# Sorted experts on one core: the keys' transfers issued by ScalarE, with changes of order

## The chip, the core and the metric

The kernel runs on one core of a Trainium2 chip. The core has a matrix engine (TensorE, PE in the profile), a vector engine (VectorE, DVE), ScalarE (ACT), GpSimd (POOL) and SyncE (SP), which only issues transfers. Each engine works through its own list of instructions in order, and they meet by semaphores; matmul results go to eight PSUM banks. The metric is the device time of one execution in microseconds (us), lower is better.

## What is computed

Eight images of 192 channels and 32 x 32 points go through three layers, each with a residual: a convolution with linear attention on quantized values, causal attention with 6 heads, and a mixture of 4 experts of which each token takes the best 2. Cut to what matters:

```
x = x + conv(group_norm(x))            # xs=spike(gn(x)); q,k,v=spike(conv_bn(xs)); kv=k@v; a=spike(q@kv); conv_bn(a)
t = tokens(x)                          # 1024 tokens of 192 for an image
q, k, v = ln(t) @ Wq, ln(t) @ Wk, ln(t) @ Wv
t = t + softmax(causal(q @ k.T / sqrt(32))) @ v @ Wo + bo
p = softmax(ln(t) @ gate_w + gate_b); keep the best 2 of 4, renormalized
t = t + sum over the 2 kept e of  p[e] * (gelu(ln(t) @ w1[e] + b1[e]) @ w2[e] + b2[e])
```

## The kernel before, in words

**One image.** `front` makes the convolution layer, the norm, its turn to channels ("turn"), the products of q, k and v ("qk", "v"), and then the maxima of the scores ("maxima", 72 items, which need keys, heads and v). `attend` makes the exponentials and the products with v in 36 steps. A tail makes the output projection, the second norm and the gate with the routing.

**Sorted experts.** An image's tokens are scattered to the table `us` in DRAM, ordered by expert (`scatter`, 16 indirect transfers by GpSimd in four pairs of tiles, line 1282), in 11 blocks of 256 rows. For each block GpSimd fetches the weights of its expert (lines 1296 for `w1b` and 1305 for `w2b`, three buffers), SyncE loads the rows (`load_block`, line 553), TensorE turns them, and three units of two hidden chunks follow: ten products of the first layer (line 977), ScalarE's activation (L1185, L1192), twelve products of the second (line 998). Results go to the table `ys`, and GpSimd gathers them back (`gather`, 16 indirect transfers, line 1320) for the weighted sum.

**What sets the order.** `window(img)` is written once for every engine: it goes through the steps of the experts, one unit a step (33 for an image, 9 blocks of the image before and 2 of its own), and runs the next image's front beside it, as an `Aside`: a stage with the number `s` in `FRONT_AT` is due at step `paced(s)`, by the table `PACE`. Step 13 to 31 of `PACE` hold the products of kv, the attention of the convolution, the norm and the turn. Window 0 has only 6 units, since there are no experts yet; there TensorE multiplies without use (`idle_products`, line 697) where it would otherwise stand. The last window has some 42 steps and no front beside it.

**The keys.** `qk_all` holds the copies of the q and k products of two halves b (512 tokens) in three parts each; the attention needs them spread so that each head's 32 rows stand at their own place. The heads of q are spread by SyncE (lines 532 and 535); the keys are spread by GpSimd (`spread_keys`, lines 1252 and 1254: 12 transfers a half, 9 for the first half of image 0), at steps 18 and 20, after the scatter. ScalarE copies the qk products (line 1086) and those of v (line 1104) from PSUM; VectorE writes the low parts (line 1533).

**The weight pieces.** The experts' weights are split into a high and a low half once: a piece is loaded by SyncE into a stage buffer, ScalarE writes the high half (line 1212 at the start, 1129 in the attention of image 0), VectorE the low one (line 1720), and SyncE stores the record. `pieces` are done in the start, in two stage buffers, `later_pieces` in `attend(0)` at the steps `LATER_AT`, all in stage buffer 1.

## Time and profile before

| | |
|---|---|
| time, median of 3 runs | 1733.46 us (1732.64 to 1735.31) |
| profiled execution | 1735.78 us, its span 1734.0 us |
| granted clock of TensorE, mean | 0.942 of full speed |
| busy: TensorE, VectorE, ScalarE, GpSimd | 85%, 69%, 48%, 35% |
| chain that ended last | TensorE 48%, VectorE 25%, GpSimd 7%, ScalarE 6% |

The span is nearly the whole time: 1.8 us lie outside it. The busy shares say how full an engine is in the mean, the chain says who was waited for. The run falls into a start and the attention of image 0 (to about 175 us), a window with few experts (to about 355), six steady windows of some 195 us, and the last window with the final sum (from about 1528). A wait in brackets at a row is the idle time of that engine just before the row, with what ended it.

### The profile page before, as it was taken

The page shows a single profiled execution, that of the slowest core. Times are in us where ns is not written, and L with a number is a line of the kernel's source. Part 1 is how long each engine was busy: PE and PEld are TensorE (multiplying, and loading weights), DVE is VectorE, ACT ScalarE, POOL GpSimd, SP SyncE. Part 2 cuts the span into 40 slices and gives each one's busy share as a digit, 9 for nine tenths or more (in the row PEclk, how much of TensorE's full clock was granted, in tenths as well). Part 3 has the DMA queues.
Part 4 walks back from the last instruction along what each step waited for, and adds up shares of the span by engine and source line. Part 5 has one row for each costly group of instructions (what it writes and reads, how often), then busy time and mean ns, then how long its engine had stood idle before and what let it go on. Part 6 is the DMA issues. An engine that isn't in the chain of part 4 may idle for free.

```text
span 1734.0 us, 33013 instructions
## 1 busy us (share of the span) xinstructions
PE 1473.8 (85%) x12855; PEld 1047.7 (60%) x12855; DVE 1196.7 (69%) x2652; ACT 837.5 (48%) x1444; POOL 599.9 (35%) x677
## 2 busy tenths in 40 slices
PE   6689687998989898988989899998989898997792
PEld 3334344566755676566754677566755676576682
DVE  6476657677686768778687778777787768764352
ACT  3207212564546554564446544564546554564561
POOL 2300161024540273324540273314540273326523
PEclk9889788999999999999999999999999999998896
DMA  3315324134750556334741456334741456327672
GB/s 109 109 69 175 106 91 140 56 109 141 218 159 27 156 181 193 99 112 147 202 133 60 151 160 214 105 104 138 227 144 42 132 172 204 102 82 252 188 255 89
DMA packets 114861, 240.71 MB, mean 139 GB/s; under 512 B 17889, under 2 KB 75233, under 8 KB 113937
## 3 DMA queue, kind: packets, MB, share of 16 engines
q0 software_dynamic: 45120, 157.14, 28.5%
q1 hardware_dynamic: 68400, 79.55, 15.1%
q8 instruction: 102, 1.67, 0.4%
q10 hardware_dynamic: 1184, 1.91, 0.4%
q14 instruction: 55, 0.44, 0.1%
HBM read 168.59 MB, written 51.26 MB: 127 GB/s over the span
## 4 chain that ended last, share of the span: by engine, by line
PE 48%; DVE 25%; issue 8%; POOL 7%; ACT 6%; DMA 3%; SPq 2%; POOLq 0%; DVEq 0%; ACTq 0%
PE ps L977 9%; PE ps L941 9%; DVE mx L1541 8%; PE ps L998 7%; PE ps L684 4%; POOL us L1282 4%; PE ps L649 4%; DVE room L1829 3%; PE ps L834 3%; ACT room L1185 2%; PE ps L728 2%; PE ps L656 2%; DVE tmp L1458 2%; PE ps L697 2%; PE ps L861 1%
## 5 line engine op out<-in xcount | busy, mean ns | idle before, releaser
L1185 ACT ACTIVATE room<-ps,w1b 128x256 f32<-128x256 f32 x528 | 221.4, 471 | 340.2 <-PE ps L977 339.3
L977 PE MATMUL ps<-uhs,w1b 128*128 128x256 f16 x1584 | 326.3, 286 | 26.8 <-DMA w1b<-wrec,widx 16.6
L1829 DVE SCALAR_TENSOR_TENSOR room<-room 128x512 f16<-128x512 f32 x264 | 181.7, 689 | 202.3 <-ACT room L1192 199.8
L998 PE MATMUL ps<-w2b,room 128*128 128x192 f16 x3168 | 315.3, 251 | 4.7 <-issue 4.7
L1152 ACT ACTIVATE room<-ps 128x1024 f32<-128x1024 f32 (+3 forms) x288 | 224.4, 811 | 183.5 <-PE ps L688 138.6
L1541 DVE TENSOR_REDUCE mx<-ps 128x2 f32<-128x1024 f32 (+3 forms) x288 | 261.8, 950 | 56.3 <-PE ps L838 40.1
L998 PEld LDWEIGHTS ps<-w2b,room 128*128 128x128 f16 x3168 | 275.4, 100 | 29.6 <-issue 7.6
L977 PE MATMUL ps<-uls,w1b 128*128 128x256 f16 x1056 | 276.0, 286 | 0.0
L941 PE MATMUL ps<-room,v 128*64 128x512 f32 (+3 forms) x1152 | 232.4, 487 | 8.2 <-DVE o L1774 8.2
L1296 POOL DMA_INDIRECT w1b<-wrec,widx x88 | 86.7, 985 | 384.7 <-ACT room L1185 371.4
L834 PE MATMUL ps<-qk 96*128 96x512 f16 (+3 forms) x576 | 153.6, 336 | 60.8 <-DVE mx L1541 29.5
L977 PEld LDWEIGHTS ps<-uhs,w1b 128*128 128x128 f16 x1584 | 156.5, 102 | 69.0 <-issue 32.3
L1192 ACT ACTIVATE room<-room 128x512 f16<-128x512 f32 x264 | 166.4, 630 | 24.5 <-PE ps L998 0.4
L684 PE MATMUL ps<-qk 98*64 98x512 f16 (+3 forms) x1152 | 155.1, 330 | 11.5 <-DVE mx L1541 6.7
L1305 POOL DMA_INDIRECT w2b<-wrec,widx x88 | 86.8, 986 | 218.1 <-DVE y_sb L1810 206.2
L1282 POOL DMA_INDIRECT us<-u,slot x128 | 130.0, 1016 | 67.1 <-issue 36.5
L834 PEld LDWEIGHTS ps<-qk 96*128 96x128 f16 x576 | 53.6, 100 | 117.7 <-DVE mx L1541 65.5
L977 PEld LDWEIGHTS ps<-uls,w1b 128*128 128x128 f16 x1056 | 108.4, 103 | 17.7
L684 PEld LDWEIGHTS ps<-qk 98*64 98x64 f16 x1152 | 61.6, 109 | 94.8 <-issue 42.7
L1265 POOL TENSOR_TENSOR norm_pow<-norm_var,minus_half 128x4 f32<-128x4 f32 x16 | 16.6, 1036 | 264.1 <-DVE norm_var L1398 264.1
L941 PEld LDWEIGHTS ps<-room,v 128*64 128x64 f32 x1152 | 65.9, 137 | 40.1 <-DVE o L1774 12.6
L1135 ACT ACTIVATE uhs<-ps 128x512 f16<-128x512 f32 x88 | 51.8, 588 | 70.8 <-PE ps L917 70.6
(217 smaller groups left out, 2536.9 us busy)
## 6 DMA issues: line engine op xcount, KB each, us to landing
ub<-us SPq DMA_DIRECT2D x88, 256.0 KB, 3.1
ys<-y_sb SPq DMA_DIRECT2D x88, 192.0 KB, 2.2
xc<-x_ch SPq DMA_DIRECT2D x8, 768.0 KB, 6.1
qk<-qk_all SPq DMA_DIRECT2D x96, 64.0 KB
out<-acc SPq DMA_DIRECT2D x16, 384.0 KB, 3.1
qk<-qk_all POOLq DMA_DIRECT2D x93, 64.0 KB
us<-w2b POOLq DMA_DIRECT2D x2, 2816.0 KB, 19.2
t<-x_tok SPq DMA_DIRECT2D x7, 768.0 KB, 4.5
```

The lines of the kernel that those rows point to most:

```text
L684: mm = pe.matmul(ps[keys, bank, q0:QB], k4[:, h, kc * P + keys.start:kc * P + keys.stop], q4[:, h, b * QB + q0:(b + 1) * QB], start=True, ...
L834: mm = pe.matmul(ps[:, bank, 0:width], q4[0:3 * D, h, t * P:(t + 1) * P], k4[0:3 * D, h, half * QB:half * QB + width], start=True, stop=no ...
L941: mm = pe.matmul(ps[a * 2 * D:(a + 1) * 2 * D, bank, q0:QB], v32[:, kc * PAIRS + pair, a * D:(a + 2) * D], p32[j % N_P32][:, a, q0:QB], st ...
L977: mm = pe.matmul(ps[:, bank, c * BLK:(c + 1) * BLK], rec[:, part + col:part + col + P], a[:, half, :], start=(n == 0), stop=(n == 4))
L998: mm = pe.matmul(dst, hid[:, s, tok], rec[:, part + n * C:part + (n + 1) * C], start=(n == 0 and t == 0 and m == 0), stop=(n == HC - 1 and ...
L1152: act.activation(p32[j % N_P32][:, :, q0:QB], ps[:, bank:bank + 2, q0:QB], ACT.Exp, scale=scale).then_inc(e_done, 1)
L1185: ins = act.activation(h32[:, s, half], ps[:, w.bank[("unit", unit)], half], ACT.Gelu, scale=1 / (U_SCALE * W_SCALE), bias=bias1(g)[:, 2 * ...
L1192: act.activation(h_h[:, s, :], h32[:, s, :], ACT.Copy, scale=A_SCALE).then_inc(h_hi, 1)
L1282: nc.gpsimd.indirect_dma_start(us[img % 2], bass.IndirectOffsetOnAxis(ap=slot[:, img % 2, t, k:k + 1], axis=0), u[:, t, :], None).then_inc ...
L1305: nc.gpsimd.indirect_dma_start(w2b32[g % N_WB][:, :], None, wrec2, bass.IndirectOffsetOnAxis(ap=widx[:, img % 2, j:j + 1], axis=0)).then_i ...
L1541: V.tensor_reduce(mx[:, half, t, 2 * pair:2 * pair + 2], ps[:, bank:bank + 2, 0:width], AX.X, ALU.max)\
L1829: V.scalar_tensor_tensor(out=h_l[:, s, :], in0=h32[:, s, :], scalar=A_SCALE, in1=h_h[:, s, :], op0=ALU.mult, op1=ALU.subtract)\
```

## The change

Parts of the change: (1) `spread_keys` goes from GpSimd's program to ScalarE's: the first half is issued after the fourth qk copy, the second after the sixth. (2) Expert 1's two weight pieces go from the start into `attend(0)`; there are now six later pieces, at other steps, and the records are stored in other places of SyncE's order. (3) `PACE` has two more points. (4) SyncE loads the blocks of rows that come from the image of the window itself not before step `OWN_LOAD`; the first fetch of expert weights in image 0 is at the same step. (5) The scatter's last two quarters go to steps 17 and 22, in the last window all stand one step apart. (6) The gathers of the last window are put at four steps instead of one, and its weighted sums move by a step or two. (7) Fewer idle products in window 0: 8 halved to 4 where there were 28, all others halved. (8) GpSimd's power for the next front moves from step 15 to 16.

```diff
@@ -96,9 +96,9 @@
...
             "high": 25, "low": 25, "qk": 26, "qk_lo": 26, "v": 29, "maxima": 31}
-PIECE_AT = (10, 21.5, 21.5, 21.5, 29, 30.5)
-HIGH_AT = (8.5, 16, 16, 16, 25.5, 29)
-LATER_AT = (4, 12, 20, 28)
+PIECE_AT = (10, 21.5, 21.5, 21.5)
+HIGH_AT = (8.5, 16, 16, 16)
+LATER_AT = (2, 7, 13, 18, 23, 28)
 MOVED = 16 * 3
@@ -109,13 +109,15 @@
...
 LATE = 9
-PACE = ((0, 0), (3, 1.5), (12.5, 9.5), (26, 17), (31, 21.5), (47.5, 33.5), (60, 46))
+PACE = ((0, 0), (3, 1.5), (12.5, 9.4), (16, 11.4), (17.5, 13), (26, 18), (31, 22), (47.5, 33.5), (60, 46))
 COMBINE_AT = (4, 7, 11, 14)
-LAST_COMBINE_AT = (41, 43, 45, 47)
+LAST_COMBINE_AT = (40, 43, 46, 49)
 TURN_AT = 33
-SCATTER_AT = (13, 14, 16, 17)
-KEYS_AT = (18, 20)
+SCATTER_AT = (13, 14, 17, 22)
+LAST_SCATTER_AT = (13, 14, 15, 16)
 GATHER_AT = 32
+LAST_GATHER_AT = (34, 37, 40, 43)
+OWN_LOAD = 23
 
@@ -474,8 +476,8 @@
...
 
-        pieces = [("head", 0), ("tail", 0)] + [(kind, e) for e in range(2) for kind in ("in", "out")]
-        later_pieces = [(kind, e) for e in range(2, EXPERTS) for kind in ("in", "out")]
+        pieces = [("head", 0), ("tail", 0)] + [(kind, 0) for kind in ("in", "out")]
+        later_pieces = [(kind, e) for e in range(1, EXPERTS) for kind in ("in", "out")]
         n_first = 2
@@ -567,14 +569,16 @@
...
                 if img == 0:
-                    following.until(w.turn_step(0) - 8)
+                    following.until(OWN_LOAD)
                     load_block(0)
...
                     for g in w.blocks:
-                        if w.turn_step(g) == i and g + 2 < BLOCKS:
+                        own = g + 2 >= NBLK * img and img + 1 < B
+                        at_step = max(w.turn_step(g), OWN_LOAD) if own else w.turn_step(g)
+                        if at_step == i and g + 2 < BLOCKS:
                             load_block(g + 2)
@@ -613,14 +617,13 @@
...
             Aside(front(0)).finish()
-            store_record(0, 4)
-            store_record(1, 6)
+            store_record(0, len(pieces))
             rows_of_maxima(0, 1)
...
                 load_later(i)
-                if i == 2:
-                    store_record(2, len(pieces) + 2)
-            store_record(3, n_pieces)
+                if i % 2 == 0:
+                    store_record(i // 2, len(pieces) + i)
+            store_record(EXPERTS - 1, n_pieces)
             sp.dma_start(wrec2.rearrange("(e p) c -> p e c", p=P)[:, :, R_B2 // 2:REC2 // 2],
@@ -693,6 +696,7 @@
...
                     pe.wait_ge(gate_used, at(gate_used, 0, 1))
+                    n //= 2
                 for _ in range(n):
@@ -717,7 +721,7 @@
...
                         if img <= 1:
-                            idle_products(img, IDLE["q"])
+                            idle_products(img, IDLE["q"] if img == 0 else 8)
                         if not later:
@@ -1045,6 +1049,20 @@
...
 
+            def spread_keys(img, b):
+
+                tok = slice(b * QB, (b + 1) * QB)
+                act.wait_ge(qk_hi, at(qk_hi, img, QK_PARTS * (b + 1)))
+                act.wait_ge(qk_lo, at(qk_lo, img, QK_PARTS * (b + 1)))
+                for r in range(4 if img or b else 3):
+                    row = slice(D * r, D * r + D)
+                    for n, (q, k) in enumerate(ROWS):
+                        dst = slice(D * n, D * n + D)
+                        if r < 2:
+                            act.dma_start(k4[dst, r, tok], qk[row, k, 1, tok]).then_inc(keys_in[b], 16)
+                        else:
+                            act.dma_start(k4[dst, r:HEADS:2, tok], qk[row, k, 1:3, tok]).then_inc(keys_in[b], 16)
+
             def front(img, later):
@@ -1085,6 +1103,8 @@
...
                                    scale=A_SCALE / (U_SCALE * W_SCALE)).then_inc(qk_hi, 1)
+                    if i == QK_PARTS:
+                        spread_keys(img, 0)
                 if not later:
@@ -1094,6 +1114,7 @@
...
                         act.dma_start(k4[dst, 3:HEADS:2, 0:QB], qk[row, k, 1:3, 0:QB]).then_inc(heads_in[0], 16)
+                spread_keys(img, 1)
                 for t in range(0, NT, 2):
@@ -1125,7 +1146,8 @@
...
                 act.wait_ge(stage_in[1], 16 * (len(pieces) // 2 + i + 1))
-                act.wait_ge(rec_out[e % 2], 32)
+                if e >= 2:
+                    act.wait_ge(rec_out[e % 2], 32)
                 act.activation(piece_high(kind, e), stage[:, 1, 0:piece_columns(kind)], ACT.Copy, scale=W_SCALE)\
@@ -1239,21 +1261,6 @@
...
 
-            def spread_keys(img, b):
-
-                tok = slice(b * QB, (b + 1) * QB)
-                pool.wait_ge(qk_hi, at(qk_hi, img, QK_PARTS * (b + 1)))
-                pool.wait_ge(qk_lo, at(qk_lo, img, QK_PARTS * (b + 1)))
-                for r in range(4 if img or b else 3):
-                    row = slice(D * r, D * r + D)
-                    for n, (q, k) in enumerate(ROWS):
-                        dst = slice(D * n, D * n + D)
-                        if r < 2:
-                            pool.dma_start(k4[dst, r, tok], qk[row, k, 1, tok]).then_inc(keys_in[b], 16)
-                        else:
-                            pool.dma_start(k4[dst, r:HEADS:2, tok], qk[row, k, 1:3, tok])\
-                                .then_inc(keys_in[b], 16)
-
             def power_of_front(img):
@@ -1333,14 +1340,13 @@
...
                         gate_exp_of_block_1(img)
-                    if i == 15 and img + 1 < B:
+                    if i == 16 and img + 1 < B:
                         power_of_front(img + 1)
-                    if i in SCATTER_AT:
-                        n = 2 * SCATTER_AT.index(i)
+                    scatter_at = SCATTER_AT if img + 1 < B else LAST_SCATTER_AT
+                    if i in scatter_at:
+                        n = 2 * scatter_at.index(i)
                         scatter(img, (n, n + 1))
-                    if i in KEYS_AT and img + 1 < B:
-                        spread_keys(img + 1, KEYS_AT.index(i))
-                    if i == 20 and img == 0:
+                    if i == OWN_LOAD and img == 0:
                         for g in range(N_WB):
@@ -1351,7 +1357,9 @@
...
                             done = g + 1
-                    if i == GATHER_AT and img:
+                    if img == B - 1 and i in LAST_GATHER_AT:
+                        gather(img - 1, LAST_GATHER_AT.index(i))
+                    if i == GATHER_AT and 0 < img < B - 1:
                         for r in range(NT // 2):
@@ -1360,8 +1368,6 @@
...
             power_of_front(0)
-            spread_keys(0, 0)
-            spread_keys(0, 1)
             for img in range(B):
```

What it does to the order of the instructions, first on ScalarE, in a steady window, around the copies of qk and v. Before:

```order
424 L1086 ACTIVATE qk_all<-ps 128x512 x2
425 L1185 ACTIVATE room<-ps,w1b 128x256 x2
426 L1192 ACTIVATE room<-room 128x512
427 L1086 ACTIVATE qk_all<-ps 128x512
428 L1104 ACTIVATE v<-ps 128x6x2x32 x2
429 L1185 ACTIVATE room<-ps,w1b 128x256 x2
430 L1192 ACTIVATE room<-room 128x512
431 L1104 ACTIVATE v<-ps 128x6x2x32 x2
432 L1185 ACTIVATE room<-ps,w1b 128x256 x2
433 L1192 ACTIVATE room<-room 128x512
```

With the change (the lines of the kernel are moved: 1086 is 1104 now, 1104 is 1125, 1185 and 1192 are 1207 and 1214, and 1062 and 1064 issue the keys):

```order
445 L1104 ACTIVATE qk_all<-ps 128x512
446 L1062 DMA qk<-qk_all 32x512 x6
447 L1064 DMA qk<-qk_all 32x2x512 x6
448 L1104 ACTIVATE qk_all<-ps 128x512
449 L1207 ACTIVATE room<-ps,w1b 128x256 x2
450 L1214 ACTIVATE room<-room 128x512
451 L1104 ACTIVATE qk_all<-ps 128x512
452 L1062 DMA qk<-qk_all 32x512 x6
453 L1064 DMA qk<-qk_all 32x2x512 x6
454 L1125 ACTIVATE v<-ps 128x6x2x32 x2
455 L1207 ACTIVATE room<-ps,w1b 128x256 x2
456 L1214 ACTIVATE room<-room 128x512
```

Twelve transfers stand between the fourth and the fifth qk copy, and twelve between the sixth and the first copy of v.

On TensorE, in a steady window, around the products of kv (line 751 before, 755 now). Before:

```order
2822 L885 MATMUL ps<-chosen,ones 128x8
2823 L885 MATMUL ps<-chosen,ones 128x4
2824 L751 MATMUL ps<-room 96x96 x16
2825 L977 MATMUL ps<-uhs,w1b 128x256 x2
2826 L977 MATMUL ps<-uls,w1b 128x256
2827 L977 MATMUL ps<-uhs,w1b 128x256
```

With the change:

```order
2819 L889 MATMUL ps<-chosen,ones 128x4
2820 L981 MATMUL ps<-uhs,w1b 128x256 x2
2821 L981 MATMUL ps<-uls,w1b 128x256
2822 L981 MATMUL ps<-uhs,w1b 128x256
2823 L981 MATMUL ps<-uls,w1b 128x256
2824 L981 MATMUL ps<-uhs,w1b 128x256 x2
2825 L981 MATMUL ps<-uls,w1b 128x256
2826 L981 MATMUL ps<-uhs,w1b 128x256
2827 L981 MATMUL ps<-uls,w1b 128x256
2828 L755 MATMUL ps<-room 96x96 x16
2829 L1002 MATMUL ps<-w2b,room 128x192 x12
```

The ten products of an expert unit stood behind the products of kv and stand ahead of them now. In the same way, one more unit stands ahead of the turn (line 656 before).

On GpSimd, in the last window, around the gathers. Before:

```order
269 L1296 DMA w1b<-wrec,widx 128x1158
270 L1305 DMA w2b<-wrec,widx 128x1344
271 L1320 DMA yg<-ys,slot 128x192 x8
272 L1320 DMA tmp<-ys,slot 128x192 x8
273 L1296 DMA w1b<-wrec,widx 128x1158
274 L1305 DMA w2b<-wrec,widx 128x1344
275 L1296 DMA w1b<-wrec,widx 128x1158
276 L1305 DMA w2b<-wrec,widx 128x1344
```

With the change:

```order
245 L1303 DMA w1b<-wrec,widx 128x1158
246 L1312 DMA w2b<-wrec,widx 128x1344
247 L1327 DMA yg<-ys,slot 128x192 x4
248 L1303 DMA w1b<-wrec,widx 128x1158
249 L1312 DMA w2b<-wrec,widx 128x1344
250 L1327 DMA yg<-ys,slot 128x192 x4
251 L1303 DMA w1b<-wrec,widx 128x1158
252 L1312 DMA w2b<-wrec,widx 128x1344
253 L1327 DMA tmp<-ys,slot 128x192 x4
254 L1303 DMA w1b<-wrec,widx 128x1158
255 L1312 DMA w2b<-wrec,widx 128x1344
256 L1327 DMA tmp<-ys,slot 128x192 x4
```

The sixteen gathers stood in one block behind the weight fetches of a block of experts; now four stand between two pairs of fetches.

## Rows read from the trace of the kernel before

**Rows 1.** Page, part 1: busy us (share of span) xinstructions.
```profile
PE 1473.8 (85%) x12855; PEld 1047.7 (60%) x12855; DVE 1196.7 (69%) x2652; ACT 837.5 (48%) x1444; POOL 599.9 (35%) x677
```

**Rows 2.** Page, part 4: shares of the chain by engine.
```profile
PE 48%; DVE 25%; issue 8%; POOL 7%; ACT 6%; DMA 3%; SPq 2%; POOLq 0%; DVEq 0%; ACTq 0%
```

**Rows 3.** Busy time by window; clock, DMA share, GB/s at the end.
```profile
core 0: us, PE busy (x) PEld busy (x) DVE busy (x) ACT busy (x) POOL busy (x), PEclk, DMA share, GB/s
575.00:770.00 195.00, 174.89 (x1578) 126.95 (x1577) 146.37 (x329) 103.26 (x180) 74.11 (x84) 0.96 0.46 143
1528.00:1734.00 206.00, 148.07 (x1445) 134.20 (x1443) 87.81 (x192) 99.80 (x201) 84.20 (x84) 0.86 0.55 181
```

**Rows 4.** Timeline: start us, us, engine, line, op, out<-in [idle <-releaser]; ScalarE.
```profile
72.00 0.62 ACTq L1095 DMA_DIRECT2D qk<-qk_all  x1
...
75.99 1.64 ACT L1104 ACTIVATE v<-ps 128x384 f32<-128x384 f32 x4 [3.46 <-PE ps L649]
```

**Rows 5.** Timeline of GpSimd, a steady window: six key transfers.
```profile
636.03 3.07 POOL L1252 DMA_DIRECT2D qk<-qk_all  x6 [1.18 <-DVE qk_all L1533]
```

**Rows 6.** Timeline of ScalarE and VectorE, a steady window, qk copies.
```profile
638.17 1.18 ACT L1086 ACTIVATE qk_all<-ps 128x512 f16<-128x512 f32 x2
639.85 0.84 ACT L1185 ACTIVATE room<-ps,w1b 128x256 f32<-128x256 f32 x2 [0.49 <-PE ps L977]
640.78 0.63 ACT L1192 ACTIVATE room<-room 128x512 f16<-128x512 f32 x1
...
642.12 0.68 DVE L1533 SCALAR_TENSOR_TENSOR qk_all<-ps,qk_all 128x512 f16<-128x512 f32 x1
```

**Rows 7.** Timeline of TensorE, same window: v products, first maximum.
```profile
642.86 0.26 PE L649 MATMUL ps<-win_h,ah 128*128 128x192 f16 x1 [0.16 <-DVE qk_all L1533]
...
648.52 0.22 PE L834 MATMUL ps<-qk 96*128 96x128 f16 x1
```

**Rows 8.** Two short stretches by window; PEclk is the granted clock.
```profile
624.00:628.00 4.00, 3.89 (x24) 3.75 (x25) 3.96 (x10) 1.02 (x1) 3.09 (x4) 0.59 0.85 297
1645.00:1656.00 11.00, 7.55 (x43) 5.73 (x44) 1.16 (x2) 2.39 (x6) 3.81 (x5) 0.52 0.91 325
```

**Rows 9.** Timeline of TensorE, steady window: waits for VectorE.
```profile
603.79 1.20 PE L751 MATMUL ps<-room 128*96 128x96 f16 x16 [3.30 <-DVE room L1460]
...
624.11 1.22 PE L656 MATMUL ps<-kst,room 128*128 128x128 f32 x7 [2.45 <-DVE room L1416]
```

**Rows 10.** Timeline at the start of the kernel, VectorE and TensorE.
```profile
56.22 1.93 DVE L1720 SCALAR_TENSOR_TENSOR w1b<-room,w1b 128x768 f16<-128x768 f32 x2 [4.37 <-ACT w1b L1212]
...
60.41 1.97 PE L656 MATMUL ps<-kst,room 128*128 128x128 f32 x8 [7.31 <-DVE room L1416]
...
88.99 0.29 PE L834 MATMUL ps<-qk 96*128 96x128 f16 x1 [11.73 <-DMA qk<-qk_all]
```

**Rows 11.** Loads of late weight pieces (line L612), issue to landing.
```profile
DMA to landing us min/median/max: 3.7/5.4/8.1
```

**Rows 12.** Timeline of SyncE's queue and ScalarE, attention of image 0.
```profile
133.49 1.17 SPq L542 DMA_DIRECT2D qk<-mrow  x2
...
132.70 1.48 ACT L1129 ACTIVATE w1b<-room 128x1536 f16<-128x1536 f32 x1
...
166.79 1.16 ACT L1129 ACTIVATE w2b<-room 128x1152 f16<-128x1152 f32 x1 [0.25 <-DMA room<-w_exp]
...
174.60 0.38 ACT L1152 ACTIVATE room<-ps 128x256 f32<-128x256 f32 x1 [0.50 <-PE ps L688]
```

**Rows 13.** Timeline of TensorE, window 0: idle products, first maximum.
```profile
197.15 8.32 PE L697 MATMUL ps<-win_h 128*128 128x512 f16 x28
...
258.81 0.23 PE L834 MATMUL ps<-qk 96*128 96x128 f16 x1 [3.22 <-DMA qk<-qk_all]
```

**Rows 14.** Timeline of GpSimd, last window: first gather, weight load.
```profile
1622.16 0.95 POOL L1320 DMA_INDIRECT yg<-ys,slot  x1 [2.10 <-DMA ys<-y_sb]
...
1642.87 0.94 POOL L1296 DMA_INDIRECT w1b<-wrec,widx  x1 [0.31 <-issue]
```

**Rows 15.** Timeline of TensorE, last window: waits for weights.
```profile
1584.30 0.38 PE L977 MATMUL ps<-uhs,w1b 128*128 128x256 f16 x2 [1.76 <-DMA w1b<-wrec,widx]
...
1647.46 0.58 PE L977 MATMUL ps<-uhs,w1b 128*128 128x256 f16 x2 [12.52 <-DMA w1b<-wrec,widx]
```

## The prediction

> **What bounds the kernel now.** I read the shares of the page first: TensorE is busy 85% of the span and no other engine is above 69% [rows 1]. The chain that ended last runs through TensorE for 48% and VectorE for 25% [rows 2], so the kernel is bound by TensorE wherever it isn't waiting for somebody. Then the busy time by image: a steady window of 195 us has 174.9 us of TensorE work, 146.4 of VectorE, 103.3 of ScalarE and 74.1 of GpSimd [rows 3]. Of the five engines GpSimd is thus the one with most room, and an engine with room costs nothing unless somebody waits for it. The last window (206 us) has only 148.1 us of TensorE [rows 3]: there is something to win there. So I looked, stage by stage, for what TensorE waits for, and what the moved instructions do to the engines that it waits for.
>
> **1. The keys go from GpSimd to ScalarE.** This is the largest term. One half of the keys is 12 transfers. What ScalarE pays to issue one is seen at the start of the kernel, where it issues six by itself: the first begins at 72.00 and the next instruction, a copy of v, begins at 75.99 [rows 4], right behind the sixth: 3.99/6 = 0.66 us by the distance, 0.62 by the first row itself. I take 0.63, so 12 cost 7.55 us, in which ScalarE copies nothing. GpSimd pays 3.07 for six [rows 5], so the price is nearly the same; what differs is who waits for the payer. GpSimd's 12.4 us per image lie in a window where it is idle for 120 us, and TensorE has no wait for the keys in a steady window: that cover makes the removal worth nothing. On ScalarE they stand between the copies that free TensorE's banks.
>
> I walk one steady window, in the clock of the profile. In the program of the change ScalarE does: fourth qk copy, 12 transfers, fifth qk copy, one expert unit, sixth qk copy, 12 transfers, two copies of v. Its fourth copy now begins at 638.17 [rows 6]; the wait ahead of the transfers is for copies and low parts that are done by then. The walk, with copies of 0.60, a unit of 0.84 + 0.63 and a low part of VectorE of 0.68 [rows 6]:
> - transfers of the first half: 638.4 to 646.0; fifth copy to 646.6; expert unit to 648.1; sixth copy to 648.7, its low part to 649.4;
> - transfers of the second half: 649.4 to 657.0; the first v copies to 658.1; a unit, the turned tokens and the other two v copies to 661.2.
>
> TensorE begins the products of v before 642 now, and the only wait among them is 0.16 us for a low part [rows 7]. It needs the banks of the fifth copy, so it waits until 646.6 + 0.7 = 647.3: a stall of some 5.7 us. The first item of the maxima needs the copies of v and stands until 658.1, the second until 661.2. Now TensorE has both items and the expert rows behind them done at 650.42 (the items begin at 648.52 [rows 7], 1.9 us of other work included); with the change it has the same work done at 661.3. That is **+10.9 us** for one image. Nothing later gives it back: TensorE is the busy engine, and the maxima behind it go at VectorE's pace. Bounds: 5.7 us (only the first stall counts), and 10.9 plus what a colder clock adds. As for that, in the 4 us from 624 on, behind the wait of 2.45 us, the granted clock is 0.59 [rows 8], thus near 1.2 GHz for most of them: 4 x 0.41 = 1.6 us of work lost. Two such periods would add 3.3.
>
> What the row and the Trainium skill say of the same thing: by "DMA: Bandwidth & Descriptors", section "Issuing engines are not separate DMA queues", spreading the starts over engines saves only the sequencer's time, which is usually small against the transfer. Were it small here, 12 starts would cost next to nothing; that is a rival below.
>
> **2. The pace of the next image's front.** The table moves stages between steps 13 and 31 later by half a step to one. By the order of instructions one expert unit now stands ahead of the products of kv, and one ahead of the turn of the normed tokens, where TensorE now waits 3.30 and 2.45 us for VectorE [rows 9]. A unit is ten products of 0.11 us, 1.1 us: both waits shrink by about that, and no more, since VectorE is busy without a break ahead of the first and waits for GpSimd's power ahead of the second. Gain 1.9 us for an image, bounds 0 and 5.75 + 3 (both waits and the half clock behind them). The power moves from step 15 to 16 and now stands behind a pair of weight loads (1.0 + 1.0 us and 0.3 between), which may give back 1 us; it is in the bounds.
>
> Six windows (images 2 to 7 in front): 6 x (10.9 - 1.9) = **+54 us**; bounds 6 x 2 = 12 and 6 x 13 = 78.
>
> **3. The start and the attention of image 0.** Two weight pieces of expert 1 leave the start. There VectorE waits 4.37 us for one of them, then spends 1.93 on it, and TensorE waits 7.31 us for the turn [rows 10]: 6.3 us come free. Later TensorE waits 11.73 us for the keys and heads of the first maximum at 88.99 [rows 10], since SyncE's queue issued its heads behind a load; now the heads are issued earlier, but ScalarE issues 9 + 6 + 12 transfers ahead of the copies of v, 27 x 0.63 = 17 us. I get 83.4 for the first maximum, so 5.6 us are kept.
> They are lost again in the attention. Four pieces become six, in one buffer: load, high half on ScalarE, low half on VectorE, next load. A load takes 5.4 us in the middle and 8.1 at most [rows 11]; with 1.48 or 1.16 for the high half, 1.93 or 1.36 for the low half and about 0.6 between, a round takes 9.2 us in the mean and 12 at worst. The slots are now 5 or 6 steps apart, and a step is 48 us / 36 = 1.3 us (from about 127 to 175), so 6.6 to 8 us. Today they are 8 steps apart and the last one waits 0.25 us [rows 12]. ScalarE sets the pace there and stands for every late piece: from the second load, which SyncE issues behind the rows of the maxima at 133.5 to 134.7 [rows 12], the last high half ends at 178 (loads of 5.4) to 190 (of 8.1), less the 5.6 of the start, and then some 8 steps, 10.5 us, follow. The end goes from 175.0 [rows 12] to between 181 and 191. The stores of records, which lengthen loads, are beside some of them: I take 183, so **+8 us**, bounds 0 and +16.
>
> **4. Window 0.** 28 idle products of 8.32 us keep TensorE's clock while the input, ready within the first microsecond of them, waits [rows 13]; now 4 stand there: -5. The other idle products are halved; where they ended with the input (the turn) it becomes a plain wait, and the clock can fall: +1. The keys of image 1 come late: the first maximum at 258.81 [rows 13] waits for v copies behind 24 starts, to about 267: +6 to +8. Net **+2 us**, bounds -6 and +7.
>
> **5. The last window.** 16 gathers of 1.25 us stand in one block from 1622.16, and the weight load behind them starts at 1642.87 [rows 14]; TensorE waits 12.52 us for it [rows 15], and from 1645 to 1656 its granted clock is 0.52 [rows 8]. Now four gathers stand between pairs of loads: 5.0 + 2.5 us of GpSimd in a block of about 6.7 us, with three buffers of lead. The wait and its cold start, 12.5 + 4 us, go. Against it the scatter's third quarter stands ahead of the load that TensorE waits 1.76 us for at 1584.30 [rows 15]: four scatters of 1.28, 5.1 us later, of which the wait for the next load, due at the same time as before, takes back part: +1.5. Net **-15 us**, bounds -18 and -8.
>
> **Sum.** 54 + 8 + 2 - 15 = +49 us on the profiled execution of 1735.78, so 1784.8. That execution is 2.3 us above the median of 1733.46: against the median, **1782**. The own blocks' loads that SyncE holds until step 23, and the scatter's last quarter at step 22, I take as nothing: the own blocks' turn comes after step 27, and a load lands in 3 us.
>
> **Rivals.**
> - Only one of the two stalls counts (chance 0.18). For it: the copies of v need no more than that their banks are read, and TensorE may find expert work between. Against it: ScalarE also does that expert work. Then 6 x (5.7 - 1.9) = 23, and 23 + 8 + 2 - 15 = +18: 1751.
> - The start of a transfer costs ScalarE little in the steady state, and the rest wins (0.11): this is the other side. Place: the two blocks of 12. Below 0.3 us a start the first block (3.6 us) fits into ScalarE's idle time ahead of its fifth copy, and beyond that point every window gains. Then -1.9 x 6 = -11, +6 at the start, -4 in window 0, -15 at the end: -24, so 1709. Against it stand the rows of ScalarE itself [rows 4]. The Trainium skill's rule named above is this rival.
> - The new waits also cost clock, and knock on to the attention (0.08): one cold period of 1.7 us or more in each window, 10 to 20 us above the sum: 1797.
> - The change of the pace and the last window just pay for a half-sized stall (0.03): no change.
>
> **How the numbers follow.** The sum's own case has 0.60, from 1765 to 1797. The range 1742 to 1812 takes in the first rival and the third, and leaves out the second and the extremes. This kernel's measurement can tell about 0.2% (3.5 us) from no change. Slower 0.85, within it 0.04, faster 0.11.
>
> **What would show it.** In the profile after: rows of ScalarE's queue, twelve in a row of about 0.63 us, twice an image, with no ScalarE work within; TensorE idle about 5.7 us ahead of a v product and twice about 3 ahead of the first maxima, released by ScalarE; a period of about 203 us for an image, from the 194 to 195 that one of them takes now [rows 3]; a TensorE wait of 3.3 that becomes 2. ScalarE waits for pieces in the attention of image 0. In the last window no wait above 3 us for weights. I am wrong if the starts on ScalarE are far shorter, if the period stays at 194, or if the first load behind the gathers is still late.

## The result, and the profile after

The changed kernel takes 1784.53 us (median of 3 runs, 1784.52 to 1792.63) against 1733.46 before: 1.031 times the time before, 95% interval [1.026, 1.035]. The forecast was 1782. The profiled execution took 1784.53 us, its span is 1782.7 us and the mean granted clock 0.943, as before (0.942). The page's busy times, chain by engine and by line, to be set beside [rows 1, 2]:

```profile
PE 1460.2 (82%) x12787; PEld 1039.8 (58%) x12787; DVE 1195.8 (67%) x2652; ACT 833.7 (47%) x1444; POOL 509.6 (29%) x488
...
PE 42%; DVE 27%; ACT 8%; ACTq 7%; issue 7%; POOL 6%; DMA 2%; SPq 0%; POOLq 0%; DVEq 0%
DVE mx L1547 9%; PE ps L945 9%; PE ps L981 8%; PE ps L1002 6%; PE ps L687 5%; POOL us L1289 4%; ACTq L1064 4%; ACTq L1062 3%; DVE room L1835 2%; PE ps L838 2%; ACT room L1207 2%; PE ps L652 2%; DVE tmp L1464 2%; PE ps L732 2%; PE ps L865 1%
```

By these busy times, which leave out ScalarE's issuing of transfers, no engine has more to do than before (TensorE 1473.8 before, VectorE 1196.7), yet the span is 48.7 us longer: TensorE waits more. New in the chain is "ACTq", ScalarE's issuing of transfers, with 7% of the span (125 us) where it had 0%, by its lines 1062 and 1064, the keys.

TensorE's waits by what ended them (engine and line that waited, engine and line waited for: us in total, times, longest):

```profile
PE ps L652 <- DVE qk_all L1539: 45.8, 14, 7.9
PE ps L838 <- ACT v L1125: 37.1, 15, 4.3
...
PE ps L659 <- DVE room L1422: 16.1, 9, 3.7
...
PE ps L755 <- DVE room L1466: 13.0, 8, 2.8
...
PE ps L981 <- DMA w1b<-wrec,widx: 6.4, 1, 6.4
```

The first two are new: 45.8 us at the products of v, for the low part of a qk copy, and 37.1 us at the maxima, for the copies of v. The waits that the pace was to shrink are smaller: 13.0 for eight at the products of kv (23.3 before) and 16.1 at the turn (22.3 before). The wait for weights is 6.4 us once, where the longest was 12.5 [rows 15].

A steady window of the change, ScalarE first. These rows answer to [rows 6]:

```profile
653.39 0.58 ACT L1104 ACTIVATE qk_all<-ps 128x512 f16<-128x512 f32 x1
653.66 3.18 ACTq L1062 DMA_DIRECT2D qk<-qk_all  x5
656.87 4.08 ACTq L1064 DMA_DIRECT2D qk<-qk_all  x6
661.00 0.60 ACT L1104 ACTIVATE qk_all<-ps 128x512 f16<-128x512 f32 x1 [7.04 <-issue]
...
664.35 3.81 ACTq L1062 DMA_DIRECT2D qk<-qk_all  x6
668.18 5.14 ACTq L1064 DMA_DIRECT2D qk<-qk_all  x6
673.42 0.87 ACT L1125 ACTIVATE v<-ps 128x384 f32<-128x384 f32 x2 [9.89 <-issue]
```

The first block of twelve runs from 653.06 to 660.9, the second from 664.35 to 673.3, and ScalarE's next copies have idle times of 7.04 and 9.89 us before them that nothing released ("issue"). TensorE in the same stretch, answering to [rows 7]:

```profile
662.38 0.34 PE L652 MATMUL ps<-win_h,ah 128*128 128x192 f16 x1 [5.18 <-DVE qk_all L1539]
...
674.44 0.22 PE L838 MATMUL ps<-qk 96*128 96x128 f16 x1 [3.08 <-ACT v L1125]
...
677.05 0.29 PE L838 MATMUL ps<-qk 96*128 96x128 f16 x1 [2.22 <-ACT v L1125]
```

5.18 us at the banks, then 3.08 and 2.22 for the copies of v: the three stalls of the walk (5.7, and two of about 3), in the places where it put them. It is so in each of the six steady windows: 5.0 to 5.5 us at the banks, then 1.6 to 4.0 and 2.2 us for the copies of v.

Cut at the last product with v of an image's attention, the span falls into four parts:

| part | before, us | after, us | difference | forecast |
|---|---|---|---|---|
| start and attention of image 0 | 174.4 | 184.7 | +10.3 | +8 |
| window 0 | 180.7 | 179.1 | -1.6 | +2 |
| six steady windows | 1170.6 (195.1 each) | 1229.4 (204.9 each) | +58.8 (+9.8 each) | +54 (+9.0) |
| last window | 208.3 | 189.5 | -18.8 | -15 |
| sum | 1734.0 | 1782.7 | +48.7 | +49 |

### The profile page after: what moved, and what is told of

Its sections match the earlier page's. It is cut to its first block, busy times and chain, and to the rows that moved or that the text cites. A ratio compares the mean times of both kernels' runs of the same rounds, so it can differ in the third digit from the quotient of the medians.

```text
span 1782.7 us, 32880 instructions
## 1 busy us (share of the span) xinstructions
PE 1460.2 (82%) x12787; PEld 1039.8 (58%) x12787; DVE 1195.8 (67%) x2652; ACT 833.7 (47%) x1444; POOL 509.6 (29%) x488
## 4 chain that ended last, share of the span: by engine, by line
PE 42%; DVE 27%; ACT 8%; ACTq 7%; issue 7%; POOL 6%; DMA 2%; SPq 0%; POOLq 0%; DVEq 0%
DVE mx L1547 9%; PE ps L945 9%; PE ps L981 8%; PE ps L1002 6%; PE ps L687 5%; POOL us L1289 4%; ACTq L1064 4%; ACTq L1062 3%; DVE room L1835 2%; PE ps L838 2%; ACT room L1207 2%; PE ps L652 2%; DVE tmp L1464 2%; PE ps L732 2%; PE ps L865 1%
## 5 line engine op out<-in xcount | busy, mean ns | idle before, releaser
L981 PE MATMUL ps<-uhs,w1b 128*128 128x256 f16 x1584 | 313.8, 279 | 26.3 <-DVE uls L1748 10.4
L1002 PE MATMUL ps<-w2b,room 128*128 128x192 f16 x3168 | 311.2, 249 | 3.3 <-issue 3.3
L981 PE MATMUL ps<-uls,w1b 128*128 128x256 f16 x1056 | 267.1, 279 | 0.0
L945 PE MATMUL ps<-room,v 128*64 128x512 f32 (+3 forms) x1152 | 236.6, 495 | 7.4 <-DVE o L1780 7.4
L838 PE MATMUL ps<-qk 96*128 96x512 f16 (+3 forms) x576 | 157.1, 339 | 82.6 <-ACT v L1125 37.1
L842 PE MATMUL ps<-mask_qk,identb 128*128 128x128 bf16 x384 | 81.3, 231 | 0.0
```

The costliest lines, as they stand in the source:

```text
L838: mm = pe.matmul(ps[:, bank, 0:width], q4[0:3 * D, h, t * P:(t + 1) * P], k4[0:3 * D, h, half * QB:half * QB + width], start=True, stop=no ...
L945: mm = pe.matmul(ps[a * 2 * D:(a + 1) * 2 * D, bank, q0:QB], v32[:, kc * PAIRS + pair, a * D:(a + 2) * D], p32[j % N_P32][:, a, q0:QB], st ...
L981: mm = pe.matmul(ps[:, bank, c * BLK:(c + 1) * BLK], rec[:, part + col:part + col + P], a[:, half, :], start=(n == 0), stop=(n == 4))
L1002: mm = pe.matmul(dst, hid[:, s, tok], rec[:, part + n * C:part + (n + 1) * C], start=(n == 0 and t == 0 and m == 0), stop=(n == HC - 1 and ...
```

## The experiments

The kernel before took 1731 to 1732 us in the three sets of runs below; a ratio is to it. "Period" is the mean of the six steady windows, cut as above, from the profiled execution. That of the kernel before took 1735.78, some 4 us above these medians. The code of the steady windows is the same in the kernel before, in e7 and in e9, and their periods are 195.1, 194.5 and 194.3: a difference below about 1 us in a period says nothing.

**e1: the keys back on GpSimd, all else as changed.**

```diff
-                    if i == QK_PARTS:
-                        spread_keys(img, 0)
...
-                spread_keys(img, 1)
+                    if i in KEYS_AT and img + 1 < B:
+                        spread_keys(img + 1, KEYS_AT.index(i))
```

> The changed kernel with the keys' transfers back on GpSimd at steps 18 and 20, all else as changed. Theory (ScalarE's starts stall the banks and the v copies): the period of a steady image falls from 204.9 to about 193, six times 11.5 us, and window 0 loses another 8 us: 1784.5 - 77 = about 1707. Rival (the longer period comes from the moved scatter, pace or loads, and the starts only fill idle time): it stays above 1760.

Measured: 1762.53 us, ratio 1.017 [1.015, 1.020]. The start and window 0 gained as foreseen (their end is at 344.3, from 363.8), but the period only went from 204.9 to 204.4, where 193 was expected: the median lies at the rival's number (above 1760). TensorE's waits show why, below with one such wait and what GpSimd and SyncE did ahead of it:

```profile
PE ps L922 <- DMA ub<-us: 42.6, 7, 8.2
```

```profile
624.50 1.23 POOL L1288 DMA_INDIRECT us<-u,slot  x1 [0.30 <-issue]
634.13 3.05 POOL L1258 DMA_DIRECT2D qk<-qk_all  x6 [8.40 <-DVE qk_all L1542]
...
645.96 3.20 POOL L1260 DMA_DIRECT2D qk<-qk_all  x6
...
655.97 0.97 POOL L1288 DMA_INDIRECT us<-u,slot  x1 [0.30 <-issue]
...
659.83 0.88 SPq L556 DMA_DIRECT2D ub<-us  x2
...
666.65 1.09 PE L922 MATMUL ps<-kst,ub 128*128 128x128 f32 x4 [8.20 <-DMA ub<-us]
```

The stalls of the keys are gone and a new one stands there: seven waits of 42.6 us in all for the rows of an own block. The scatter's last quarter, moved to step 22, now stands behind 24 key transfers, ends at 656.9, the rows' load follows at 659.83 and TensorE waits 8.20 us at 666.65. In the changed kernel the same quarter ends at 671.7, the load is issued at 675.78 and TensorE turns the rows at 687.74 without a wait. GpSimd has no keys ahead of the quarter there, and TensorE comes later because it stood still for ScalarE; the runs don't separate the two. So undoing one part of a change had shown another part's cost, not its own.

**e2: the kernel before, with only the keys on ScalarE.** The edit is the reverse of e1's, made on the kernel before.

> The kernel before with only the keys' transfers moved to ScalarE. Theory: each steady image is 12 to 12.5 us longer (there is no gain of the pace to set against it) and window 0 about 9: 1733.5 + 74 + 9 = about 1816. Rival (the cost needs the other changes): below 1750.

Measured: 1821.78 us, ratio 1.051 [1.049, 1.053]; the period is 208.4, so 13.3 us for an image; start and attention +3.2, window 0 +7.2, last window the same. The stalls are those of the changed kernel:

```profile
671.71 0.34 PE L651 MATMUL ps<-win_h,ah 128*128 128x192 f16 x1 [5.48 <-DVE qk_all L1534]
...
683.68 0.26 PE L836 MATMUL ps<-qk 96*128 96x128 f16 x1 [2.90 <-ACT v L1123]
...
685.80 0.29 PE L836 MATMUL ps<-qk 96*128 96x128 f16 x1 [1.54 <-ACT v L1123]
```

The keys alone do more than the whole change: 90 us of the medians, against 51. The view by stretches of time tells more. Its rows are the six steady windows of the kernel before, of e2 and of the changed kernel; the second number is their length, then come the busy times of TensorE (products and weight loads), VectorE, ScalarE and GpSimd, and the granted clock is third from the end:

```profile
355.10:1525.70 1170.60, 1048.32 (x9444) 760.47 (x9440) 875.61 (x1962) 617.33 (x1075) 442.41 (x498) 0.97 0.46 142
365.50:1616.00 1250.50, 1064.36 (x9444) 772.48 (x9440) 875.07 (x1963) 613.21 (x1075) 368.49 (x354) 0.95 0.44 133
363.80:1593.20 1229.40, 1046.17 (x9445) 756.56 (x9442) 874.49 (x1963) 614.20 (x1075) 372.59 (x354) 0.97 0.44 135
```

In e2 the same 9444 products take TensorE 16.0 us longer, at a granted clock of 0.95 in place of 0.97. So of the 13.3 us for an image 10.6 are waiting and 2.7 are slower products. In the changed kernel the products take no longer than before.

**e3: the changed kernel, with the second half's starts behind the copies of v.**

```diff
-                spread_keys(img, 1)
+                if img == 0:
+                    spread_keys(img, 1)
                 for t in range(0, NT, 2):
...
+                if img:
+                    spread_keys(img, 1)
```

> The changed kernel, with the 12 starts of the second half behind the four copies of v (images 1 to 7) instead of ahead of them. Theory A (any block of 9 us on ScalarE's list stops TensorE, since the expert units need ScalarE every 5 us): the waits for v of 3.1 and 2.2 us turn into waits of the units, and only some 2 us an image come back: about 1772. Theory B (only the copies of v are waited for): 5.3 us an image go, 1784.5 - 32 = about 1752.

Measured: 1796.72 us, ratio 1.038 [1.035, 1.040]: 12 us worse than the changed kernel, where both theories had it better. TensorE:

```profile
667.38 0.34 PE L653 MATMUL ps<-win_h,ah 128*128 128x192 f16 x1 [5.36 <-DVE qk_all L1543]
...
678.49 0.23 PE L839 MATMUL ps<-qk 96*128 96x128 f16 x1 [1.22 <-ACT v L1127]
...
688.43 0.40 PE L839 MATMUL ps<-qk 96*128 96x256 f16 x1 [5.46 <-DVE mx L1551]
...
687.08 0.69 DVE L1839 SCALAR_TENSOR_TENSOR room<-room 128x512 f16<-128x512 f32 x1 [6.41 <-ACT room L1218]
```

The wait at the copies of v fell to 1.22 us, but 5.46 us came at a maximum, for VectorE, which itself stood 6.41 us for ScalarE's part of an expert unit, with the reductions of the maxima queued behind that. The period is 207.1. Theory A has the mechanism, the wait that moves to the expert units, but it expected a gain of 12 us and it became a loss of 12. Neither of the two places that were tried for the second block of twelve was free. Starts put in one or two at a time, between the copies and the units, were not tried.

**e4: as e1, and the pieces of expert 1 back in the start.**

```diff
-PIECE_AT = (10, 21.5, 21.5, 21.5)
-LATER_AT = (2, 7, 13, 18, 23, 28)
+PIECE_AT = (10, 21.5, 21.5, 21.5, 29, 30.5)
+LATER_AT = (4, 12, 20, 28)
...
```

> As e1, and the weight pieces of expert 1 back in the start. Theory (six pieces in one stage buffer make the attention of image 0 17.7 us longer, against 7.4 won at the start): 10 us less than e1, about 1697. Rival (the attention of image 0 is longer for another reason): within 3 us of e1.

Measured: 1762.77 us, ratio 1.019 [1.017, 1.020], no difference to e1. The attention of image 0 ends at 177.0 against 172.6 in e1: leaving the pieces late is worth 4.4 us there, not minus 10. In e1 the first maximum comes at 71.0, in e4 at 89.4, so the start wins 18.4 us and the attention gives back 14.0. That the two totals agree all the same comes from the periods (202.8 in e4, 204.4 in e1), whose code in the steady windows is the same: with the wait for rows in it the period varies between 198.6 and 206.8 from window to window, so this pair can't settle the pieces by its total.

**e5: as e1, with the scatter and the own loads as before too.**

```diff
-SCATTER_AT = (13, 14, 17, 22)
+SCATTER_AT = (13, 14, 16, 17)
...
-                        at_step = max(w.turn_step(g), OWN_LOAD) if own else w.turn_step(g)
-                        if at_step == i and g + 2 < BLOCKS:
+                        if w.turn_step(g) == i and g + 2 < BLOCKS:
```

> As e1 (keys on GpSimd), and the scatter of images 0 to 6 and SyncE's loads of the own blocks as in the kernel before; pace, pieces, gathers and idle products stay as changed. Theory, read from e1's trace: its period of 204.4 us has a new wait of 7 us for rows, because the last scatters stand behind the 24 key transfers. It goes, and the period falls to 192 or 193: 1762.5 - 6 x 11.5 = about 1693. Rival (pace or something else makes e1's period long, and the wait for rows only moves): above 1720.

Measured: 1711.19 us, ratio 0.989 [0.986, 0.992]: faster than the kernel before. The period is 195.6, so the scatter's place and the held loads together account for 8.8 of e1's 204.4; it is not below the 195.1 of the kernel before, where 192 to 193 was expected (1693 in all), and with the keys on GpSimd the pace gives nothing.

**e6: the changed kernel (keys on ScalarE), with the scatter and the own loads as before.** The same edit as from e1 to e5.

> The changed kernel (keys on ScalarE) with the scatter and the own loads as in the kernel before. Theory: with the keys on ScalarE GpSimd is through with the scatter in time either way and no row is waited for, so the place of the scatter is worth nothing there: within 8 us of 1784.5. Rival (the later scatter costs as much as it does in e1): about 1742.

Measured: 1786.91 us, ratio 1.032 [1.030, 1.034], period 204.9, as in the changed kernel. The later scatter and the held loads cost 8.8 us an image with the keys on GpSimd and nothing with them on ScalarE. e6 and e5 differ only by the keys: 9.3 us for an image, 5.6 in window 0 (179.3 and 173.7), 13.6 at the end of the attention of image 0 (184.3 and 170.7), 76 us of the medians.

**e7: the kernel before, with only the last window changed.**

```diff
+LAST_GATHER_AT = (34, 37, 40, 43)
-LAST_COMBINE_AT = (41, 43, 45, 47)
+LAST_COMBINE_AT = (40, 43, 46, 49)
+LAST_SCATTER_AT = (13, 14, 15, 16)
...
-                    if i == GATHER_AT and img:
+                    if img == B - 1 and i in LAST_GATHER_AT:
+                        gather(img - 1, LAST_GATHER_AT.index(i))
+                    if i == GATHER_AT and 0 < img < B - 1:
```

> The kernel before with only the last window changed (gathers at four steps, sums and scatter there). Theory: the stall of 12.5 us and its cold clock go, of the 18.8 us that the last window lost in the changed kernel: 1732 - 18 = about 1714. Rival (part of the 18.8 came from the windows before): 1725.

Measured: 1717.47 us, ratio 0.992 [0.990, 0.993]; the last window takes 191.7 us, from 208.3. By the medians the gain is 13.6 us, by the two profiled spans 18.5; the theory had 18, and the rival's 1725 is ruled out. In the changed kernel's trace the block behind the gathers waits no more, and one wait for weights is left, for the load that now stands behind the scatter; its pair of products takes 0.58 us, where the pair at 1584.30 took 0.38 [rows 15], and the granted clock of the 2 us from there is 0.50, so the clock had fallen as well:

```profile
1655.70 0.58 PE L981 MATMUL ps<-uhs,w1b 128*128 128x256 f16 x2 [6.41 <-DMA w1b<-wrec,widx]
```

It was 1.76 and 2.27 us before and is 6.41: 2.4 us more.

**e8: the kernel before, with only the pace and the power's step changed.**

```diff
-PACE = ((0, 0), (3, 1.5), (12.5, 9.5), (26, 17), (31, 21.5), (47.5, 33.5), (60, 46))
+PACE = ((0, 0), (3, 1.5), (12.5, 9.4), (16, 11.4), (17.5, 13), (26, 18), (31, 22), (47.5, 33.5), (60, 46))
...
-                    if i == 15 and img + 1 < B:
+                    if i == 16 and img + 1 < B:
```

> The kernel before with only the pace of the front and the step of its power changed. The prediction had 1.9 us an image, bounds 0 and 8.8. By e2 against the changed kernel (208.4 and 204.9 a period) it is 3.5. Theory: 7 x 3 = 21 us less, about 1711. Rival (the units only change places, as VectorE and GpSimd set the stage): within 5 us of 1732.

Measured: 1738.79 us, ratio 1.005 [1.003, 1.006]: 7.7 us slower, which neither the theory (1711) nor the rival (within 5 us) had. The period of the profiled execution is 195.2, against 195.1, but that execution is the fastest of four (1735.47), and the kernel before's lies above its medians; so the pace alone gains nothing and, by the medians, costs about 1 us a window. The waits that the prediction named did shrink, and others grew:

```profile
PE ps L658 <- DVE room L1419: 18.6, 8, 7.2
PE ps L753 <- DVE room L1463: 12.6, 8, 2.4
...
PE ps L651 <- DVE qk_all L1536: 10.9, 7, 2.0
PE ps L712 <- DVE gn_v L1446: 9.3, 7, 3.5
...
PE ps L979 <- DVE uls L1745: 8.4, 11, 0.9
...
PE ps L743 <- ACT tmp L1068: 8.1, 6, 1.4
```

At the products of kv 23.3 became 12.6, at the turn 22.3 became 18.6; but 10.9 us stand at the products of v for a low part (1.3 before), 9.3 at the group norm's values (3.4), 8.4 for low parts of turned tokens (1.6), 8.1 for ScalarE's copies (2.1). In the steady windows TensorE's products take 1035.4 us, from 1048.3, at a granted clock of 0.98, and it waits 13.5 us more: what the clock gave, the new waits took. By these waits VectorE and ScalarE hold the stage, and an expert unit put ahead of a waiting product moved the wait to the next ones.

**e9: as e5, and the pace as before.** What is left of the change are the later pieces, the last window and the idle products.

> As e5, and the pace and the power's step as before: what is left of the change is the pieces, the last window and the idle products. Theory (the pace is worth nothing while the keys are on GpSimd, as e8 showed: 195.2 a period against 195.1): within 4 us of e5, 1708 to 1714. Rival (the pace gives 3 us an image once the start is shifted): 1730.

Measured: 1707.30 us, ratio 0.987 [0.985, 0.989], period 194.3. It has the lowest median of all, 1.3% below the kernel before and 77 us below the changed one; e5's interval overlaps with its own, so that the pace costs the 4 us between them is likely by e8 and not shown by this pair.

**e10: as e6, with only the first half's keys on ScalarE.**

```diff
-                spread_keys(img, 1)
                 for t in range(0, NT, 2):
...
+                    if i == KEYS_AT[1] and img + 1 < B:
+                        spread_keys(img + 1, 1)
```

(the second in GpSimd's program)

> As e6 (scatter as before), with only the first half's 12 keys on ScalarE and the second half's on GpSimd. e6 has a period of 204.9, e5 with none on ScalarE 195.6. Theory (each block stalls by itself: 5.2 us at the banks, 5.3 at the copies of v): about 200, and 1748. Rival (the stall is that of the two blocks together, the first alone is hidden by the work between): 196, 1722.

Measured: 1744.78 us, ratio 1.007 [1.005, 1.009], period 200.6, halfway between 195.6 and 204.9. TensorE:

```profile
641.48 0.34 PE L651 MATMUL ps<-win_h,ah 128*128 128x192 f16 x1 [5.90 <-DVE qk_all L1555]
...
652.24 0.23 PE L837 MATMUL ps<-qk 96*128 96x128 f16 x1 [1.22 <-ACT v L1123]
```

The stall at the banks is whole (5.90) and the one for v is down to 1.22: each block of twelve has its own cost, 5.0 us a window for the first (e10 against e5) and 4.3 for the second (e6 against e10). "Only one of the two counts" falls as a rival.

**e11: as e1, with the scatter as before but the own loads still held to step 23.**

> As e1, with the scatter's places of before, but SyncE's own loads held until step 23. Theory (the late scatter makes the new wait of e1): as e5, 1711, no wait for rows. Rival (the held loads make it): as e1, 1762, with the wait of 7 us for rows.

Measured: 1717.22 us, ratio 0.990 [0.987, 0.994], period 197.0. It can't be told from e5 (0.989 [0.986, 0.992]); waits for rows are 10.6 us in five, against 42.6 in seven. So most of e1's cost, 7.4 of the 8.8 us a window, came with the scatter's place; the other 1.4 may be the held loads'.

**e12: as e9, with the keys issued by SyncE behind the heads of q.**

```diff
                                 sp.dma_start(q4[dst, r, tok], qk[row, q, 0, tok]).then_inc(heads_in[b], 16)
+                    spread_keys(img, b)
```

> As e9, with the keys issued by SyncE behind the heads of q, half by half. SyncE pays 0.63 us a start too, so the heads and keys of a half take 16 us and both halves 32. No engine with work stands behind them, but the keys of the first half land about 8 us later than on GpSimd and the loads and stores of blocks behind the second half up to 16 us later. Theory: TensorE waits 4 to 8 us an image for keys or rows: period about 201, 1745. Rival (the queue without work hides it all): as e9.

Measured: 1777.01 us, ratio 1.026 [1.024, 1.028], period 202.8. The theory had the direction and half the size. SyncE's list and TensorE:

```profile
657.35 3.89 SPq L550 DMA_DIRECT2D qk<-qk_all  x6
661.28 4.03 SPq L553 DMA_DIRECT2D qk<-qk_all  x6
665.40 3.86 SPq L523 DMA_DIRECT2D qk<-qk_all  x6
669.31 3.84 SPq L525 DMA_DIRECT2D qk<-qk_all  x6
...
674.64 3.79 SPq L550 DMA_DIRECT2D qk<-qk_all  x6
...
686.64 3.85 SPq L525 DMA_DIRECT2D qk<-qk_all  x6
...
676.20 0.26 PE L853 MATMUL ps<-qk 96*128 96x128 f16 x1 [5.64 <-issue]
```

24 starts of a half take 16 us, the first maximum, which needs all of them, stands 5.64 us and begins 3 us after the last was issued at 673.2 (the row names no releaser, so that it waited for the landing is inferred), and the second half is not through before 690.5. An engine without computing work is no free place either when what it issues is waited for. It cost another 14 us at the start, where the attention of image 0 ends at 184.0, from 170.2 in e9.

## Why the prediction was right, and where it was not

The total came out within 3 us of the forecast, and the largest term had its mechanism right. But several terms were off and made up for each other, so that the closeness of the total is in part luck.

Per steady window, in us, from the view by stretches of time (its length less TensorE's busy time is the waiting):

| kernel | period | TensorE busy | TensorE waiting | granted clock |
|---|---|---|---|---|
| before | 195.1 | 174.7 | 20.4 | 0.97 |
| pace alone (e8) | 195.2 | 172.6 | 22.6 | 0.98 |
| keys alone (e2) | 208.4 | 177.4 | 31.0 | 0.95 |
| pace, keys on GpSimd (e5) | 195.6 | 173.1 | 22.5 | 0.98 |
| pace, keys on ScalarE (e6) | 204.9 | 174.2 | 30.8 | 0.97 |

**The keys on ScalarE: the mechanism right, the clock left out of the sum.** The walk had starts from 638.4 on, stalls of 5.7, about 3 and about 3 us, and 10.9 us for an image. The trace has 5.18, 3.08 and 2.22, and the keys alone add 10.6 us of waiting. They also add 2.7 us of slower products, 13.3 in all; the prediction kept that (3.3) for its upper bound and a rival. A start was taken at 0.63 us; the second block above took 8.95 us, 0.75 each. The Trainium skill's sentence that spreading the starts saves only a sequencer's time that is usually small relative to the transfer ("DMA: Bandwidth & Descriptors", "Issuing engines are not separate DMA queues") does not carry over to the opposite case: here that time, 16.8 us in the two blocks above, stood on the list of an engine that TensorE waits for, and the runs decide against the rival built on it.

**The pace: the mechanism wrong.** "Gain 1.9 us for an image" was to come because a unit of 1.1 us fills a wait. With the keys on GpSimd it shortens no waiting: it adds 2.2 us and gives back 2.1 of busy time (e8), and by the medians it costs. With the keys on ScalarE it is worth 3.5 (e2 208.4, e6 204.9, whose other edits lie outside the steady windows), but 3.2 of it are quicker products at a higher granted clock and 0.3 less waiting. So the +9.0 of the forecast was 10.9 less 1.9, and the +9.8 of the result is 13.3 less 3.5: a cost and a gain through the clock, both left out of the sum, nearly cancelled.

**The scatter and the own loads, "I take as nothing": right only in this company.** In the changed kernel it is nothing (e6). The reason given, that the own blocks' turn comes after step 27, is not enough: with the keys on GpSimd the same step 22 costs 7 to 9 us an image (e1 against e11 and e5).

**Start and attention of image 0: two terms too small that cancelled.** +8 was forecast and +10.3 came. It has two parts, and with the keys and the pieces of expert 1 in either place they measure:

| kernel | keys | expert 1's pieces | first maximum at | from there to the end |
|---|---|---|---|---|
| before | GpSimd | in the start | 89.0 | 85.4 |
| e2 | ScalarE | in the start | 92.3 | 85.3 |
| e5 | GpSimd | late | 70.9 | 99.8 |
| e6 | ScalarE | late | 81.7 | 102.6 |
| changed | ScalarE | late | 81.6 | 103.1 |
| forecast | ScalarE | late | 83.4 | 99.6 |

The attention is 14 to 18 us longer with the late pieces wherever the keys are, as the prediction said, and ScalarE waits for their loads as foreseen:

```profile
132.49 1.16 ACT L1151 ACTIVATE w2b<-room 128x1152 f16<-128x1152 f32 x1 [4.40 <-DMA room<-w_exp]
...
149.17 1.16 ACT L1151 ACTIVATE w2b<-room 128x1152 f16<-128x1152 f32 x1 [0.83 <-DMA room<-w_exp]
...
161.84 1.48 ACT L1151 ACTIVATE w1b<-room 128x1536 f16<-128x1536 f32 x1 [4.93 <-DMA room<-w_exp]
...
174.84 1.16 ACT L1151 ACTIVATE w2b<-room 128x1152 f16<-128x1152 f32 x1 [3.92 <-DMA room<-w_exp]
```

These four rows have 14.1 us, where the last of four waited 0.25 us [rows 12]; e5 has 12.8 at the same four. Neither change alone costs much: the keys alone +3.2 (e2), since the first maximum waits until 89.0 for its heads and keys before and hides most of their starts, and the late pieces with the keys on GpSimd win 4.4 (e1 against e4). Together the keys take 10.8 of the 18 us that the late pieces gain at the first maximum (e6 against e5), since 21 starts of keys and 6 of heads stand ahead of the copies of v, and the longer attention is no longer paid for. One sum of the prediction is off as well: 178 and 190, less 5.6 and plus 10.5, are 183 and 195, not 181 and 191; the 183 that it used is the lower of them.

**Window 0:** the terms of the forecast, -5, +1 and +6 to +8, make +2 to +4, and -1.6 came. The idle products gave -5.7 (e9 against the kernel before: 175.0 and 180.7), or -7.0 with the pace (e5: 173.7); the keys +5.6 (e6 against e5) to +7.4 (the changed kernel against e1). The step "the clock can fall" came true: the granted clock of the window is 0.86, from 0.89, and TensorE's products other than the idle ones take 118.5 us, from 112.9. What that costs of the window's length isn't separated from the -5.7.

**Last window:** -15 was -18.8, and -16.6 alone (e7). The stall and its cold start went as said. The scatter's price was 2.4 us, forecast 1.5, and it came in one wait of 6.4 us, where the prediction's signs had none above 3 for weights.

The rivals: the one with a single counting stall falls by e10, the one with cheap starts by the rows of ScalarE. The one that adds clock has its mechanism in e2, where the keys alone cost 2.7 us a window in slower products; in the changed kernel the pace gave as much back, and its 1797 did not come.

## What to carry to other kernels

Before a transfer is moved to another engine's list, count its starts, times 0.5 to 0.75 us, as work of that engine, and ask who waits for the instruction behind them; an engine that is half idle but in every loop of the busy one had no room here for twelve in a row. Of the three places tried GpSimd was the best (ScalarE +9.3 us a window by e6 against e5, SyncE +8.5 by e12 against e9), and even there what stood behind the keys could come too late (e1). When a change has many parts, undo them in pairs: one part's cost was hidden behind another's here, a cost that neither of two parts had alone came with both, and a part that shrank its own waits moved the period by nothing. Split a period into the busy time and the waiting of the busy engine: the same products can take longer at a lower granted clock, and no list of waits shows that. A wait that is filled with other work is a gain only if the engine waited for isn't the one that holds the stage.

## What was not expected of the hardware

Starts on ScalarE are not all alike: the median in the changed kernel is 0.61 to 0.63 us, but blocks of six in one steady window took 3.18 (five of them), 4.08, 3.81 and 5.14 us, up to 0.86 each, and single ones up to 2.04. GpSimd's plain starts of the same transfers took 0.53 at the median, less than ScalarE's or SyncE's (3.86 us for six). And a block's first start, recorded at 653.06, came before the fourth qk copy, at 653.39, that stands ahead of it in the list: it is so in all six steady windows, by 0.05 to 0.33 us. The start's own waits were fulfilled, and it was issued before the computing instruction ahead of it had begun. What stands behind the starts waits for them, as the next copy at 661.00 shows. The last row below is GpSimd's in the kernel before; each of the last three gives the least, median and greatest time of one start in ns.

```profile
653.06 0.57 ACTq L1062 DMA_DIRECT2D qk<-qk_all  x1
...
L1062 ACTq DMA_DIRECT2D qk<-qk_all x96: 562/613/2037, 62.4 to 1488.5; - x96
...
L1064 ACTq DMA_DIRECT2D qk<-qk_all x93: 607/627/1422, 66.3 to 1492.9; - x93
...
L1252 POOL DMA_DIRECT2D qk<-qk_all x96: 496/528/739, 70.7 to 1429.2; - x96
```
